# Tiles of gathered rows moved from GpSimd's queue to matmuls and to single-row loads by SyncE

## The chip, the cores and the metric

The kernel runs on one core of a Trainium2 chip. The metric is the device time of one launch in microseconds. The times shown are of three runs; the profile is one further execution. TensorE does the matmuls, VectorE (DVE), ScalarE (ACT) and GpSimd (POOL) the rest, and SyncE (SP) only issues DMAs. The engines run side by side and wait for one another through semaphores.

## The reference

Four graph layers follow each other on 6250 nodes with 64 features and 206,250 edges, sorted by their target `dst`:

```python
x = layernorm(x + L0(x))                  # attention, softmax over the edges of a target
x = layernorm(x + L1(x, edge_attr_32))    # messages x_t[src] * mlp(edge_attr)
x = layernorm(x + L2(x, edge_attr_64))    # attention with edge features
def agg(v): return segment_sum(v[src], dst) + v
x = layernorm(x + agg(relu(agg(x) @ W1 + b1)) @ W2 + b2)
```

Every layer needs the rows `v[src]` of its edges and sums by `dst`. The last layer does so twice (its second sum is taken after the product with W2, on 64 columns).

## The kernel before

There are five passes over the edges: pass 1 is the attention, pass 2 the gated messages (`B0` in the code), pass 3 the second attention, passes 4 and 5 the two sums of the last layer (`G0`, `G1`). A tile is 128 edges, one on each partition; a group is 8 tiles (`GROUP`), and there are 1612 tiles in 202 groups. Passes 2, 4 and 5 are also cut into 25 spans of 8 groups (`SPAN`), and two groups are left over. In each pass a tile's rows `v[src]` are brought to SBUF, and TensorE multiplies the tile with its one-hot matrix of targets (`reduce`, L1063); VectorE adds the eight results of a group to two accumulators (`add_sums`, L1477).

The rows of most tiles are fetched by GpSimd, one indirect DMA a tile (`gather_gated`, L673, and `gather_gin`, L696), into four slots of eight tiles (`gin_rows`). GpSimd may use a slot again when the group in it has been used: in pass 2 after the product with the edge's vector (`message`), in passes 4 and 5 after the reduction (`reduced`).

Some tiles of a span are not fetched but multiplied out. The table of nodes stands in SBUF in three bfloat16 parts (`parts_of`), as 49 blocks (`BLOCKS`) of 128 nodes. SyncE lays the edges' codes out as one line on all partitions (`line`, L603 and L525), ScalarE makes block numbers of it (`block_numbers`, L616 and L881), and for each of the 49 blocks a 0/1 matrix of the line's edges is written (`choose` by VectorE, L1722 and L1607; in passes 4 and 5 two of seven blocks by ScalarE's `pick`, L627 and L632). TensorE multiplies every block's matrix with the block's parts (L1379, L1280) and sums over the blocks in PSUM. ScalarE's `high` and VectorE's `join` add the three parts. The matrices stand in a ring of 14. In pass 2 five tiles of a span come about so (`SOME`), in passes 4 and 5 nine (`WIDE`): the eight of the span's last group and the first of the next group. All this is made during seven of the eight groups of the span, 7 blocks in each, by code that every engine runs in its own written order; semaphores alone tie the engines together. TensorE in passes 4 and 5 does, for each group, `blocks` and then the group's reduction; the last group of a span has no blocks and waits for `join`.

SyncE's order is written out too. In pass 2 it is one load of edge features a group (L474), two groups ahead, and one code line a span. In passes 4 and 5 it is one code line a span and nothing else. In pass 1 it loads, for each group, eight windows of `q_table` at addresses that it reads into registers (L511, L513, L514).

Of the kernel before, what the change touches and what calls it, by code (L numbers as in the profile page):

```python
# [24 lines left out]
P = 128  # L25
GROUP = 8
# [3 lines left out]
SPAN = 8  # L30
RING = 14
WIDE = 9
BY_ACT = (2, 5)
SOME = 5
EPS = 1.0e-5
CHAIN2 = 4


def build_gnn(nc, x, src, dst, edge_attr_32, edge_attr_64,
# [8 lines left out]
    N, D = x.shape  # L48
# [61 lines left out]
    with ctx:  # L110
# [74 lines left out]
        def gathers(name):  # L185
# [12 lines left out]
        starts_in = sem("starts_in")  # L198
# [5 lines left out]
        parts_in = sem("parts_in")  # L204
# [3 lines left out]
        parts_back = sem("parts_back")  # L208
# [15 lines left out]
        K1 = sems("mlp1", "staged xt_ps xt hid_ps hid leaky proj_ps proj table")  # L224
        O1 = sems("out1", "staged acc_ps added")
        K2 = sems("kv2", "staged xt_ps xt proj_ps proj table")
        O2 = sems("out2", "staged acc_ps den mixed")
        M3 = sems("gin_mid", "staged xt_ps xt sum hid_ps hid proj_ps proj")
# [14 lines left out]
        row_gathered = [sem(f"row_gathered{s}") for s in range(4)]  # L243
        dense_sems = sems("dense", "ids parts line block chosen distance picked mm high joined rows")
# [71 lines left out]
        chosen = big[:, at_ring:at_ring + (RING - 2) * ED // 2].bitcast(bf16).rearrange("p (n e) -> p n e", e=ED)  # L316
        chosen_last = [edge_in[:].rearrange("p u k f -> p (u k f)")[:, 0:ED // 2].bitcast(bf16),
                       window[:].rearrange("p u k f -> p (u k f)")[:, P:P + ED // 2].bitcast(bf16)]
        assert at_ring + (RING - 2) * ED // 2 <= BIGW - NPAD
        edge_words = edge_t[:].rearrange("p u k f -> p (u k f)")  # L320
        zeros = edge_words[0:1].bitcast(bf16)[:, 0:6 * D]
        distance = edge_words[:, 3 * D:3 * D + ED // 2].bitcast(bf16).rearrange("p (k e) -> p k e", e=P)
        lane = window[:].rearrange("p u k f -> p (u k f)")[:, 0:1]
        number = window[:].rearrange("p u k f -> p (u k f)")[:, 1:1 + BLOCKS]
        dense = product[:].rearrange("p u k f -> p (u k) f")[:, 0:WIDE + 1, :]
        line_all = onehot_t[:].rearrange("p u k e -> p (u k) e")[:, 0:WIDE, :]
        block_of = message[:].rearrange("p u k f -> p (u k f)")[:, 0:WIDE * (P + 2) // 2].bitcast(bf16).rearrange(
            "p (k e) -> p k e", e=P + 2)[:, :, 0:P]
        dense_ps = psum[:, 2:7, 0:6 * D].rearrange("p b (q f) -> p b q f", f=3 * D)
        assert WIDE == 2 * 5 - 1  # L330
# [117 lines left out]
        LINES_OUT = 16 * 5  # L448
        STORED = 16 * CHUNKS
# [17 lines left out]
        def load_edges(sp, C, edges, g, u):  # L467

            to = edge_in[:, u, :, :].rearrange("p k f -> p (k f)")[:, 0:GROUP * edges.shape[1]].rearrange(
                "p (k f) -> p k f", k=GROUP)  # L470
            if since(g, 2):
                sp.wait_ge(C["edge_ps"], g - 1)
            if not (isinstance(g, int) and g == LAST):
# [45 lines left out]
        def gated_dma(sp):  # L519
# [9 lines left out]
            def span(j, s):  # L529

                for r in range(SPAN):
                    load_edges(sp, B0, edge_attr_32, SPAN * j + r, r % 2)
                    if r == SPAN // 2 and not (isinstance(j, int) and j == SPANS - 1):
                        line(j + 1)
            line(0)
# [28 lines left out]
        def slot(t, s):  # L564

            n = (BLOCKS * s + t) % RING
            return chosen[:, n, :] if n < RING - 2 else chosen_last[n - RING + 2]
# [29 lines left out]
        def dense_lines(sp, G):  # L597

            def line(j, s):

                if not (isinstance(j, int) and j == 0):
                    sp.wait_ge(dense_sems["block"], turn_of(G) + j)
                sp.dma_start(line_all.rearrange("p k e -> p (k e)"),  # L603
                             code_line[bass.ds((j * SPAN + SPAN - 1) * EG, ED)].rearrange(
                                 "(a e) -> a e", a=1).to_broadcast([P, ED])).then_inc(dense_sems["line"], 16)
            loop_spans(sp, line)

        def dense_act(act, G):
# [11 lines left out]
            def pick(j, r, s):  # L620

                for t in range(STEP * r, STEP * (r + 1)):
                    if t % STEP in BY_ACT:
# [8 lines left out]
                        nc.scalar.activation(slot(t, s).rearrange("p (k e) -> p k e", e=P), distance, ACT.Relu,  # L632
# [19 lines left out]
            act.wait_ge(dense_sems["parts"], parts_of_pass(G))  # L652
# [24 lines left out]
        gated_each = [2 * GROUP, 2 * GROUP, 2 * GROUP, 2 * GROUP - SOME]  # L677
        gated_all = [SPANS * n + m for n, m in zip(gated_each, (GROUP, GROUP - (GROUPS * GROUP - TILES), 0, 0))]

        def gated_landed(j, r):  # L680

            return 16 * (gated_each[r % 4] * j + (gated_each[3] if r == SPAN - 1 else GROUP * (r // 4 + 1)))

        def gather_gin(pool, G, table):

            for g in range(GROUPS):
# [13 lines left out]
        def gin_landed(G, j, r):  # L700

            own = [(2 * GROUP - 1) * SPANS + GROUP, 2 * GROUP * SPANS + GROUP - (GROUPS * GROUP - TILES),
                   2 * GROUP * SPANS, GROUP * SPANS]
            before = gated_all[r % 4] + (0 if G is G0 else own[r % 4])
            each = [2 * GROUP - 1, 2 * GROUP, 2 * GROUP, GROUP][r % 4]
# [154 lines left out]
        def gated_act(act):  # L860
# [30 lines left out]
            def span(j, s):  # L891

                for r in range(SPAN):
# [5 lines left out]
                    hidden(SPAN * j + r + 1, (r + 1) % 2)  # L899
            features(0, 0)  # L900
# [451 lines left out]
        def gin_pe(pe, G):  # L1352
# [8 lines left out]
            def gathered_group(j, r, landed_now):  # L1361

                first_dense = r == 0 and not (isinstance(j, int) and j == 0)
                pe.wait_ge(row_gathered[r % 4], landed_now)
                group(SPAN * j + r, r % 2, lambda k: dense[:, GROUP, :] if first_dense and k == 0 else gin_rows[:, r % 4, k, :])

            def blocks(j, r, s):

                for t in range(STEP * r, STEP * (r + 1)):
# [4 lines left out]
                    if t == 0:  # L1374
                        for b in range((WIDE + 1) // 2):
                            nc.tensor.matmul(dense_ps[:, b].rearrange("p q f -> p (q f)"), zeros[:, 0:P], zeros,
                                             start=True, stop=False)
                    for q in range(WIDE):
                        mm = nc.tensor.matmul(dense_ps[:, q // 2, q % 2, :], slot(t, s)[:, q * P:(q + 1) * P],  # L1379
                                              parts_of[:, t, :], start=False, stop=t == BLOCKS - 1 and (q % 2 == 1 or q == WIDE - 1))  # L1380
                    mm.then_inc(dense_sems["mm"], 1)

            def span(j, s):

                for r in range(SPAN - 1):
                    blocks(j, r, s)
                    gathered_group(j, r, gin_landed(G, j, r))
# [99 lines left out]
        def mix_dve(dve, regs):  # L1487
# [66 lines left out]
            dve.wait_ge(parts_in, 16)  # L1554
# [32 lines left out]
        def gated_dve(dve, regs):  # L1587
# [51 lines left out]
            def span(j, s):  # L1639

                for r in range(SPAN):
# [58 lines left out]
        def gin_dve(dve, G, regs):  # L1700
# [43 lines left out]
            dve.wait_ge(dense_sems["parts"], parts_of_pass(G))  # L1744
            choose(0, 0, 0)
# [17 lines left out]
        def _(sp):  # L1763
# [19 lines left out]
            sp.dma_start(starts[:], start_line.rearrange("c p -> (c p)").rearrange("(a n) -> a n", a=1)).then_inc(starts_in, 16)  # L1783
            for n in range(2):
                sp.dma_start(nat_parts[:, n, :], part_line[0, P + n:P + n + PART_TILES * P].rearrange("(c e) -> c e", e=P)
                             ).then_inc(starts_in, 16)
# [8 lines left out]
            sp.wait_ge(starts_in, 48)  # L1795
            score_regs = [sp.alloc_register(f"sp_start{k}") for k in range(GROUP)]
            sp.wait_ge(K0["table"], 32 * CHUNKS)
            sp.dma_start(part_line_in, part_line[0:1, P - 1:P + PARTS + 1].to_broadcast([P, PARTS + 2])).then_inc(parts_in, 16)
            load_windows(sp, A0, score_regs, None)
            sp.wait_ge(parts_out, 16 * PART_TILES)  # L1800
            sp.dma_start(node_parts, part_sums.rearrange("(t p) f -> p t f", p=P)).then_inc(parts_back, 16)
            store_tables(sp, K1, 1)
            gated_dma(sp)
# [6 lines left out]
            dense_lines(sp, G0)  # L1810
# [4 lines left out]
            dense_lines(sp, G1)  # L1815
# [117 lines left out]
        def _(dve):  # L1933
# [42 lines left out]
            dve.wait_ge(starts_in, 48)  # L1976
# [61 lines left out]
            dve.wait_ge(parts_back, 16)  # L2038
# [131 lines left out]
```

## Time and profile before

| | |
|---|---|
| median of three runs | 10096.51 us (10095.67 to 10098.33) |
| profiled execution | 10098.67 us, span 10096.8 us |
| TensorE busy | 7802.1 us (77%) |
| VectorE busy | 6909.7 us (68%) |
| ScalarE busy | 3083.8 us (31%) |
| GpSimd busy | 7185.7 us (71%) |
| gathers of pass 2 (L673) | 1487, 1408.7 us busy |
| gathers of pass 4, of pass 5 (L696) | 1387 each, 1314.3 and 1319.9 us busy |

Busy shares are averages over five passes with different limits. A gather is 0.94 us of busy time and 0.3 us before the next, which the profile puts under "issue": the engine waited for nothing that it shows. SyncE has no busy time in the page; its DMA records stand in timelines as SPq. In a row of waits the columns are who waited, for whom, us in total, times and the longest; in a group of instructions they are the busy us, the mean ns of one, and the idle time before it with what ended it.

### The profile page before, as it was taken

The page shows a single profiled execution, that of the slowest core. Times are in us where ns is not written, and L with a number is a line of the kernel's source. Part 1 is how long each engine was busy: PE and PEld are TensorE (multiplying, and loading weights), DVE is VectorE, ACT ScalarE, POOL GpSimd, SP SyncE. Part 2 cuts the span into 40 slices and gives each one's busy share as a digit, 9 for nine tenths or more (in the row PEclk, how much of TensorE's full clock was granted, in tenths as well). Part 3 has the DMA queues.
Part 4 walks back from the last instruction along what each step waited for, and adds up shares of the span by engine and source line. Part 5 has one row for each costly group of instructions (what it writes and reads, how often), then busy time and mean ns, then how long its engine had stood idle before and what let it go on. Part 6 is the DMA issues. An engine that isn't in the chain of part 4 may idle for free.

```text
span 10096.8 us, 208642 instructions
## 1 busy us (share of the span) xinstructions
PE 7802.1 (77%) x62828; PEld 6998.4 (69%) x62828; DVE 6909.7 (68%) x17234; ACT 3083.8 (31%) x3983; POOL 7185.7 (71%) x7644
## 2 busy tenths in 40 slices
PE   5877777767878888767777767688888878888887
PEld 4766677655667676656666666577777767777776
DVE  4777777765777777766665666777777767777777
ACT  2222222212111111131111111355555535555554
POOL 4777777753777777757777777577777767777776
PEclk6677777766999999978888898799999979999998
DMA  5333333321222222234444444211111111111111
GB/s 109 79 80 79 80 80 79 79 48 36 46 46 48 46 47 46 42 86 103 104 103 103 104 104 104 65 37 37 35 38 38 35 34 35 37 37 36 37 37 31
DMA packets 1227573, 619.18 MB, mean 61 GB/s; under 512 B 1067729, under 2 KB 1096355, under 8 KB 1226676
## 3 DMA queue, kind: packets, MB, share of 16 engines
q0 software_dynamic: 241248, 352.27, 16.1%
q1 hardware_dynamic: 985556, 257.15, 11.5%
q8 instruction: 422, 6.91, 0.3%
q14 instruction: 347, 2.84, 0.1%
HBM read 587.74 MB, written 24.85 MB: 61 GB/s over the span
## 4 chain that ended last, share of the span: by engine, by line
POOL 63%; issue 23%; PE 6%; DVE 4%; DMA 3%; ACT 1%; DVEq 0%; SPq 0%; ACTq 0%; POOLq 0%
POOL work L721 26%; POOL work L696 23%; POOL work L673 14%; PE psum L1063 1%; PE psum L1379 1%; DMA work<-kv_table,src_idx 1%; DVE big L1423 0%; PE psum L1019 0%; ACT big L797 0%; PE psum L1037 0%; PE psum L1084 0%; PE psum L996 0%; DVE big L1477 0%; PE psum L1402 0%; PE psum L1178 0%
## 5 line engine op out<-in xcount | busy, mean ns | idle before, releaser
L721 POOL DMA_INDIRECT work<-kv_table,src_idx x3224 | 3042.2, 944 | 1141.5 <-issue 1017.7
L1477 DVE TENSOR_TENSOR acc<-acc,psum 64x128 f32 (+1 forms) x4040 | 1134.1, 281 | 1064.2 <-PE psum L1063 840.9
L673 POOL DMA_INDIRECT work<-xt_table,src_idx x1487 | 1408.7, 947 | 495.3 <-issue 451.6
L1379 PE MATMUL psum<-big 128*128 128x192 bf16 x18918 | 1686.8, 251 | 0.8 <-issue 0.6
L1379 PEld LDWEIGHTS psum<-big 128*128 128x128 bf16 x18918 | 1597.5, 100 | 90.9 <-issue 80.4
L696 POOL DMA_INDIRECT work<-y_table,src_idx x1387 | 1319.9, 952 | 434.6 <-issue 420.5
L696 POOL DMA_INDIRECT work<-x_table,src_idx x1387 | 1314.3, 948 | 432.9 <-issue 419.6
L1063 PE MATMUL psum<-onehot,work 128*64 128x128 f32 x6464 | 915.8, 302 | 545.1 <-DMA work<-y_table,src_idx 191.6
L1459 DVE TENSOR_TENSOR onehot<-psum,dst_rel 128x1024 f32<-128x1024 f32 x1010 | 1223.4, 1211 | 122.1 <-issue 78.3
L1063 PEld LDWEIGHTS psum<-onehot,work 128*64 128x64 f32 x6464 | 807.3, 153 | 626.7 <-issue 420.9
L1477 DVE TENSOR_TENSOR big<-big,psum 64x128 f32 (+1 forms) x4040 | 1135.0, 281 | 28.5 <-DVE acc L1477 25.1
L1037 PEld LDWEIGHTS psum<-work,onehot_t 128*128 128x128 f32 x6464 | 977.8, 239 | 217.0 <-issue 214.7
L1037 PE MATMUL psum<-work,onehot_t 128*128 128x64 f32 x6464 | 1005.4, 322 | 157.1 <-ACT onehot_t L916 142.0
L1722 DVE TENSOR_SCALAR big<-message 128x1152 bf16<-128x1152 bf16 x1576 | 1067.2, 736 | 0.2 <-DVE big L1759 0.2
L1043 PE MATMUL psum<-ident,onehot 128*128 128x128 f32 x3232 | 590.3, 342 | 470.8 <-DVE onehot L1459 459.8
L1063 PE MATMUL psum<-onehot,message 128*64 128x128 f32 (+1 forms) x6464 | 838.8, 286 | 129.9 <-DVE big L1477 129.5
L632 ACT ACTIVATE big<-edge_t,work 128x1152 bf16<-128x1152 bf16 x526 | 660.3, 1255 | 890.6 <-PE psum L1379 862.0
L1063 PEld LDWEIGHTS psum<-onehot,message 128*64 128x64 f32 (+1 forms) x6464 | 767.6, 147 | 217.3 <-DVE big L1477 173.1
L627 ACT ACTIVATE edge_t<-message,work 128x1152 bf16<-128x1152 bf16 x700 | 878.9, 1256 | 49.0 <-DVE big L1759 23.2
L1043 PEld LDWEIGHTS psum<-ident,onehot 128*128 128x128 f32 x3232 | 464.6, 174 | 582.9 <-DVE onehot L1459 515.8
L1084 PE MATMUL psum<-big,message 128*68 128x130 f32 x3232 | 610.6, 367 | 140.2 <-DVE big L1477 134.4
L1084 PEld LDWEIGHTS psum<-big,message 128*68 128x68 f32 x3232 | 554.7, 198 | 155.4 <-issue 150.3
(255 smaller groups left out, 9760.0 us busy)
## 6 DMA issues: line engine op xcount, KB each, us to landing
work<-q_table SPq DMA_DIRECT2D x3232, 32.0 KB
work<-kv_table,src_idx POOLq DMA_INDIRECT x3224
edge_in<-in_edge_attr_dram SPq DMA_DIRECT2D x201, 256.0 KB
onehot_t<-code_line SPq DMA_DIRECT2D x50, 576.0 KB
edge_in<-in_edge_attr_dram SPq DMA_DIRECT2D x201, 128.0 KB
work<-xt_table,src_idx POOLq DMA_INDIRECT x1487
work<-x_table,src_idx POOLq DMA_INDIRECT x1387
work<-y_table,src_idx POOLq DMA_INDIRECT x1387
```

The source lines that it names most:

```text
L627: nc.scalar.activation(distance, block_of, ACT.Abs, bias=number[:, t:t + 1], scale=-1.0).then_inc(dense_sems["distance"], 1)
L673: pool.indirect_dma_start(gin_rows[:, g % 4, k, :], None, xt_table, bass.IndirectOffsetOnAxis(src_idx[:, t:t + 1], 0)).then_inc(row_gather ...
L696: pool.indirect_dma_start(gin_rows[:, r % 4, k, :], None, table, bass.IndirectOffsetOnAxis(src_idx[:, t:t + 1], 0)).then_inc(row_gathered[ ...
L721: pool.indirect_dma_start(gathered_rows(u, width)[:, k, :], None, table, bass.IndirectOffsetOnAxis(src_idx[:, t:t + 1], 0)).then_inc(C["ga ...
L1037: last = nc.tensor.matmul(to[:, k * D:(k + 1) * D], onehot_t[:, u, k, :], window[:, u, k, :], start=True, stop=True)
L1043: last = nc.tensor.transpose(to[:, k // 4, k % 4 * P:(k % 4 + 1) * P], onehot[:, u, k, :], ident[:])
L1063: last = nc.tensor.matmul(to[0:width, k // 4, k % 4 * P:(k % 4 + 1) * P], of(k), onehot[:, u, k, :], start=True, stop=True)
L1084: last = nc.tensor.matmul(tile_sums(k)[0:A, :], message[:, u, k, :], coded[:, u, k, :], start=True, stop=True)
L1379: mm = nc.tensor.matmul(dense_ps[:, q // 2, q % 2, :], slot(t, s)[:, q * P:(q + 1) * P], parts_of[:, t, :], start=False, stop=t == BLOCKS ...
L1459: nc.vector.tensor_tensor(onehot[:, u, :, :], columns.unsqueeze(1).to_broadcast([P, GROUP, P]), dst_rel[:, bass.ds(g * GROUP, GROUP)].unsq ...
L1477: nc.vector.tensor_tensor(to, to, of(k)[0:width, 0:P], ALU.add).then_inc(C["added"], 1)
L1722: nc.vector.tensor_scalar(slot(t, s), block_of, float(t), None, ALU.is_equal).then_inc(dense_sems["chosen"], 1)
```

## The change

In passes 4 and 5 ten tiles of a span are multiplied out, not nine: `WIDE` is 10, and the tiles 0 and 1 of the next group are taken from the product. All matrices grow from 1152 to 1280 columns, and each block has ten matmuls. Two buffers of the ring move from other tensors into `big`; as the table that was stored from there must have left, VectorE's first `choose` and ScalarE's first `pick` of a pass wait for `stored`.

In passes 2, 4 and 5 the last tile of group 3 (`BY_ROW`) of every span but the first is fetched by SyncE, row by row. SyncE loads the tile's 128 source numbers to one partition (`row_numbers`), reads them into 16 registers at a time, and issues a DMA of one row of 64 elements for each (`fetch_rows`): eight loads of registers and 128 DMAs a span. They go into one of two buffers, `single_rows`, a span ahead. In passes 4 and 5 TensorE reads the buffer directly; in pass 2 ScalarE copies it to its place in `gin_rows`, and VectorE's product waits for that copy (`rows_put`). In pass 2 SyncE issues 16 rows behind each edge load from the second to the seventh of a span and 32 behind the eighth; in passes 4 and 5 all 128 behind the code line, and the line waits until the next numbers have landed.

```diff
@@ constants
-WIDE = 9
+WIDE = 10
+LINES = 5
+BY_ROW = 3
@@ SyncE
+        def is_by_row(g, k):
+            return SPAN <= g < SPANS * SPAN and g % SPAN == BY_ROW and k == GROUP - 1
...
+        def fetch_rows(sp, landed_now, table, regs, s, rows):
+            for at in range(len(regs) * rows[0], len(regs) * rows[1], len(regs)):
+                sp.load(regs, row_index[:, s, at:at + len(regs)])
+                for n in range(len(regs)):
+                    row = sp.snap(regs[n], min_val=0, max_val=N - 1)
+                    sp.dma_start(single_rows[at + n:at + n + 1, s, :], table[bass.ds(row, 1), :]).then_inc(landed_now[s], 16)
...
+                    if r == 0 and not last:
+                        if not (isinstance(j, int) and j < 2):
+                            sp.wait_ge(rows_put, j - 1)
+                        row_numbers(sp, j + 1, 1 - s)
+                    elif not last:
+                        if r == 1 and first:
+                            sp.wait_ge(K1["table"], 16 * CHUNKS)
+                        fetch_rows(sp, gated_rows_in, xt_table, regs, 1 - s, (r - 1, r if r < SPAN - 1 else SPAN))
...
+        def gin_dma(sp, G, table, regs):
...
+            def span(j, s):
+                last = isinstance(j, int) and j == SPANS - 1
+                if not last:
+                    if not (isinstance(j, int) and j < 2):
+                        sp.wait_ge(G["reduced"], SPAN * (j - 1) + BY_ROW + 1)
+                    row_numbers(sp, j + 1, 1 - s)
+                line(j, s, None if last else numbers_in(G, j + 1))
+                if isinstance(j, int) and j == 0:
+                    sp.wait_ge(stored, STORED if G is G0 else 2 * STORED)
+                if not last:
+                    fetch_rows(sp, gin_rows_in, table, regs, 1 - s, (0, P // len(regs)))
@@ GpSimd, pass 2 and passes 4, 5
-                    if t < TILES and not (g < SPANS * SPAN and g % SPAN == SPAN - 1 and k >= GROUP - SOME):
+                    if t < TILES and not is_by_row(g, k) and not (
+                            g < SPANS * SPAN and g % SPAN == SPAN - 1 and k >= GROUP - SOME):
...
-                    if t < TILES and not (g > 0 and r == 0 and k == 0):
+                    if t < TILES and not is_by_row(g, k) and not (g > 0 and r == 0 and k < WIDE - GROUP):
@@ ScalarE, pass 2
+                    if r == BY_ROW - 1 and not (isinstance(j, int) and j == 0):
+                        act.wait_ge(gated_rows_in[s], rows_fetched(B0, j, s))
+                        act.wait_ge(B0["message"], SPAN * j)
+                        nc.scalar.copy(gin_rows[:, BY_ROW % 4, GROUP - 1, :], single_rows[:, s, :]).then_inc(rows_put, 1)
@@ TensorE, passes 4, 5
+                    if later and r == 0 and k < WIDE - GROUP:
+                        return dense[:, GROUP + k, :]
+                    if later and r == BY_ROW and k == GROUP - 1:
+                        return single_rows[:, s, :]
...
+                if later and r == BY_ROW:
+                    pe.wait_ge(gin_rows_in[s], rows_fetched(G, j, s))
@@ VectorE, pass 2, passes 4, 5
+                    if r == BY_ROW and not (isinstance(j, int) and j == 0):
+                        dve.wait_ge(rows_put, j)
...
+            dve.wait_ge(stored, STORED if G is G0 else 2 * STORED)
             choose(0, 0, 0)
```

The order of SyncE in the loop over the spans of pass 4 is this before (L603 is the code line, ISA and REGISTER_ALU are work on registers):

```order
L660 UNCONDITIONAL_BRANCH
L660 ISA
L603 ISA
L603 DMA onehot_t<-code_line 128x1152
L602 REGISTER_ALU
L603 ISA
L603 DMA onehot_t<-code_line 128x1152
L660 REGISTER_ALU
L660 COMPARE_AND_BRANCH
```

and this after, down to the second of the first span's 128 rows (L539 are the row numbers, L651 the code line, L549 the load of 16 registers, L552 a row):

```order
L722 UNCONDITIONAL_BRANCH
L722 ISA
L539 ISA
L539 REGISTER_ALU
L539 DMA work<-in_src_dram 1x128
L648 REGISTER_ALU
L650 ISA
L651 ISA
L651 DMA onehot_t<-code_line 128x1280
L549 TENSOR_LOAD work
L551 ISA
L552 DMA work<-x_table 1x64
```

The code line now stands behind the row numbers, and the pair of L551 and L552 comes 128 times between one code line and the next, with L549 ahead of each 16.

In pass 4 TensorE's order opens so before (L1376 clears the PSUM banks, L1379 are the blocks, L1063 the reduction):

```order
L1376 MATMUL psum<-edge_t 128x384 x5
L1379 MATMUL psum<-big 128x192 x63
L1063 MATMUL psum<-onehot,work 64x128 x8
L1379 MATMUL psum<-big 128x192 x45
L1379 MATMUL psum<-big,edge_in 128x192 x9
L1379 MATMUL psum<-big,work 128x192 x9
L1063 MATMUL psum<-onehot,work 64x128 x8
```

and so after:

```order
L1453 MATMUL psum<-edge_t 128x384 x5
L1456 MATMUL psum<-big 128x192 x70
L1130 MATMUL psum<-onehot,work 64x128 x8
L1456 MATMUL psum<-big 128x192 x70
L1130 MATMUL psum<-onehot,work 64x128 x8
```

Seven blocks are 70 matmuls in place of 63 between two reductions, and the matrices all stand in `big`. GpSimd's order loses instructions and changes in nothing else: 1463 gathers of `xt_table` in place of 1487, and 1338 each of the two tables of passes 4 and 5 in place of 1387.

## Rows read from the trace of the kernel before

**Rows 1.** The page, the chain that ended last, by engine.

```profile
POOL 63%; issue 23%; PE 6%; DVE 4%; DMA 3%; ACT 1%; DVEq 0%; SPq 0%; ACTq 0%; POOLq 0%
```

**Rows 2.** Waits of POOL, 2440:4200 (pass 2), then 6700:8200 (pass 4); total, times, longest.

```profile
POOL work L673 <- DVE message L1625: 1.2, 4, 0.3
...
POOL work L696 <- PE psum L1063: 2.4, 8, 0.3
```

**Rows 3.** Waits of DVE in 2440:4200, of PE and DVE in 6700:8200.

```profile
DVE message L1625 <- DMA work<-xt_table,src_idx: 429.4, 152, 4.7
...
PE psum L1063 <- DMA work<-x_table,src_idx: 155.1, 75, 2.9
PE psum L1063 <- DVE big L1477: 67.7, 22, 3.6
...
DVE onehot L1459 <- issue: 26.7, 9, 3.1
```

**Rows 4.** Busy us: PE, PEld, DVE, ACT, POOL; then PEclk, DMA share, GB/s.

```profile
2440.00:4200.00 1760.00, 1438.19 (x13035) 1226.32 (x13035) 1297.03 (x3373) 232.37 (x455) 1330.30 (x1411) 0.96 0.26 47
...
6700.00:8200.00 1500.00, 1261.92 (x12540) 1172.09 (x12539) 1068.29 (x2384) 810.16 (x657) 1133.82 (x1202) 0.93 0.18 36
```

**Rows 5.** Timeline about a span's end in pass 4: start us, length us, instruction.

```profile
7061.14 1.96 PE L1063 MATMUL psum<-onehot,work 128*64 128x128 f32 x16 [1.20 <-DMA work<-x_table,src_idx]
...
7071.09 7.03 PE L1379 MATMUL psum<-big 128*128 128x192 bf16 x63
7078.04 1.96 PE L1063 MATMUL psum<-onehot,work 128*64 128x128 f32 x16
...
7085.24 1.96 PE L1063 MATMUL psum<-onehot,work 128*64 128x128 f32 x16
7087.13 5.37 PE L1379 MATMUL psum<-big 128*128 128x192 bf16 x63
7092.43 1.96 PE L1063 MATMUL psum<-onehot,work 128*64 128x128 f32 x16
...
7099.95 1.96 PE L1063 MATMUL psum<-onehot,work 128*64 128x128 f32 x16 [0.25 <-DMA work<-x_table,src_idx]
...
7118.38 1.25 ACT L616 ACTIVATE message<-onehot_t,work 128x1152 bf16<-128x1152 f32 x1 [10.19 <-DVE big L1722]
```

**Rows 6.** Groups of instructions by line and shape: the comparisons, ACT's picks, ACT's numbers.

```profile
L1722 DVE TENSOR_SCALAR big<-message 128x1152 bf16<-128x1152 bf16 x1576 | 1067.2, 736 | 0.2 <-DVE big L1759 0.2
L627 ACT ACTIVATE edge_t<-message,work 128x1152 bf16<-128x1152 bf16 x700 | 878.9, 1256 | 49.0 <-DVE big L1759 23.2 <-ACT message L616 2.3
...
L1607 DVE TENSOR_SCALAR big<-work 128x640 bf16<-128x640 bf16 x1225 | 495.4, 470 | 0.2 <-issue 0.2
...
L881 ACT ACTIVATE work<-work 128x640 bf16<-128x640 f32 x25 | 20.7, 828 | 67.9 <-DVE big L1607 67.9
```

**Rows 7.** SyncE: timeline of windows in pass 1, then records of L514 and L511 (ns).

```profile
1014.28 4.01 SPq L514 DMA_DIRECT2D work<-q_table  x8
...
L514 SPq DMA_DIRECT2D work<-q_table x3232: 332/333/3938, 126.4 to 6422.9; - x191
...
L511 SPq TENSOR_LOAD <-starts x404: 520/525/740, 125.5 to 6417.9; - x135
```

**Rows 8.** SyncE: the 1x42 load (timeline), the 1x1664 load and the 106x64 load (records).

```profile
12.19 0.23 SPq L1767 DMA_DIRECT2D acc<-in_src_dram  x1
...
L1783 SPq DMA_DIRECT2D starts<-start_line x1: 257/257/257, 112.2 to 112.2; - x1
...
L1773 SPq DMA_DIRECT2D nodes<-in_x_dram x1: 296/296/296, 30.3 to 30.3; - x1
```

**Rows 9.** Issues of DMAs (last: us to landing), then the code line and ACT's reading of it.

```profile
q_table<-big SPq DMA_DIRECT2D x26, 128.0 KB, 2.4
...
L603 SPq DMA_DIRECT2D onehot_t<-code_line x2: 341/424/506, 6502.0 to 6507.4; - x2
L616 ACT ACTIVATE message<-onehot_t,work x1: 1257/1257/1257, 6506.1 to 6506.1; 128x1152 bf16<-128x1152 f32 x1
```

More of the change, by code:

```diff
@@ L243, in build_gnn @@
         row_gathered = [sem(f"row_gathered{s}") for s in range(4)]
+        gated_rows_in = [sem(f"gated_rows_in{s}") for s in range(2)]
+        gin_rows_in = [sem(f"gin_rows_in{s}") for s in range(2)]
+        rows_put = sem("rows_put")
         dense_sems = sems("dense", "ids parts line block chosen distance picked mm high joined rows")
@@ L472, in load_edges @@
                 sp.wait_ge(C["edge_ps"], g - 1)
+            if numbers is not None:
+                sp.wait_ge(lines_in, numbers)
             if not (isinstance(g, int) and g == LAST):
@@ L529, in span @@
             def span(j, s):
+                last = isinstance(j, int) and j == SPANS - 1
+                first = isinstance(j, int) and j == 0
                 for r in range(SPAN):
-                    load_edges(sp, B0, edge_attr_32, SPAN * j + r, r % 2)
-                    if r == SPAN // 2 and not (isinstance(j, int) and j == SPANS - 1):
+                    load_edges(sp, B0, edge_attr_32, SPAN * j + r, r % 2,
+                               numbers_in(B0, j + 1) if r == 1 and not last else None)
+                    if r == SPAN // 2 and not last:
                         line(j + 1)
+                    if r == 0 and not last:
[6 more added lines that the diff above has]
+                        fetch_rows(sp, gated_rows_in, xt_table, regs, 1 - s, (r - 1, r if r < SPAN - 1 else SPAN))
             line(0)
@@ L595, in slot_b, with line @@
             return chosen_b[:, (BLOCKS * s + t) % RING, :]
-        def dense_lines(sp, G):
-            def line(j, s):
+        def gin_dma(sp, G, table, regs):
+            def line(j, s, numbers):
                 if not (isinstance(j, int) and j == 0):
                     sp.wait_ge(dense_sems["block"], turn_of(G) + j)
+                if numbers is not None:
+                    sp.wait_ge(lines_in, numbers)
                 sp.dma_start(line_all.rearrange("p k e -> p (k e)"),
@@ L605, in line @@
                                  "(a e) -> a e", a=1).to_broadcast([P, ED])).then_inc(dense_sems["line"], 16)
-            loop_spans(sp, line)
+            def span(j, s):
+                last = isinstance(j, int) and j == SPANS - 1
+                if not last:
[7 more added lines that the diff above has]
+                    fetch_rows(sp, gin_rows_in, table, regs, 1 - s, (0, P // len(regs)))
+            loop_spans(sp, span)
         def dense_act(act, G):
@@ L651, in dense_act @@
             block_numbers(0)
-            act.wait_ge(dense_sems["parts"], parts_of_pass(G))
+            act.wait_ge(dense_sems["chosen"], chosen_before(G) + 1)
+            act.wait_ge(stored, STORED if G is G0 else 2 * STORED)
             pick(0, 0, 0)
@@ L1359, in group, with gathered_group, rows_at @@
                 reduce(G, u, bank[0], D, rows)
-            def gathered_group(j, r, landed_now):
-                first_dense = r == 0 and not (isinstance(j, int) and j == 0)
+            def gathered_group(j, r, landed_now, s=0):
+                later = not (isinstance(j, int) and j == 0)
+                def rows_at(k):
+                    if later and r == 0 and k < WIDE - GROUP:
+                        return dense[:, GROUP + k, :]
+                    if later and r == BY_ROW and k == GROUP - 1:
+                        return single_rows[:, s, :]
+                    return gin_rows[:, r % 4, k, :]
                 pe.wait_ge(row_gathered[r % 4], landed_now)
-                group(SPAN * j + r, r % 2, lambda k: dense[:, GROUP, :] if first_dense and k == 0 else gin_rows[:, r % 4, k, :])
+                if later and r == BY_ROW:
+                    pe.wait_ge(gin_rows_in[s], rows_fetched(G, j, s))
+                group(SPAN * j + r, r % 2, rows_at)
             def blocks(j, r, s):
@@ L1374, in blocks @@
                     if t == 0:
-                        for b in range((WIDE + 1) // 2):
+                        for b in range(WIDE // 2):
                             nc.tensor.matmul(dense_ps[:, b].rearrange("p q f -> p (q f)"), zeros[:, 0:P], zeros,
```

89 lines of the change are left out of this document (50 added, 39 removed).

## The prediction

> **What bounds the kernel now.** I read the chain that ended last, then each engine's waits in pass 2 and in pass 4, then the spacing of the gathers, then SyncE's records. The chain is GpSimd's gathers and the time between them: 63% and 23% of the span [rows 1]. In steady pieces of passes 2 and 4 GpSimd waits for somebody for 1.2 and 2.4 us only [rows 2]; its other idle time lies before each gather and has no releaser, the issue share of the chain. The others wait for it: in pass 2 VectorE waits 429 us of 1760 for gathered rows, in pass 4 TensorE 155 us of 1500 [rows 3]. So these passes last as long as GpSimd issues. The spacing is 1760/1411 = 1.247 us in pass 2 and 1500/1202 = 1.248 us in pass 4 [rows 4]. A span of pass 2 has 59 gathers, 73.6 us; one of passes 4 and 5 has 55, 68.6 us.
>
> **What is removed.** Pass 2 loses one gather in each of spans 1 to 24: 24 x 1.247 = 29.9 us. Passes 4 and 5 lose those 24 and one more in each group that opens a span from group 8 to group 200, 25 of them: 49 each, 98 x 1.248 = 122.3 us. Together 152.2 us. The new spans of GpSimd are 58 x 1.247 = 72.3 us and 53 x 1.248 = 66.1 us. All of the gain is there if nobody else needs longer than these.
>
> **TensorE in passes 4 and 5.** Added: 49 matmuls of 192 columns a span. A run of 63 takes 5.30 us, from 7087.13 to the reduction at 7092.43, so 84 ns each, 4.1 us a span [rows 5]. Today it waits in 1500 us, or 21.9 spans, 155.1 us for gathers and 67.7 us for VectorE at a span's end [rows 3]: 7.1 and 3.1 us a span. Pure bookkeeping gives 68.6 - 7.1 + 4.1 = 65.6 us against 66.1. From the rows without waiting there is more room: one group's blocks and reduction take 7.2 us (7085.24 to 7092.43), so 7.8 with a tenth column block; seven of those are 54.6. The end of the span, from the reduction at 7061.14 over to the first block at 7071.09, is 9.95 us, of which the first 2.0 are counted already: 8.0 us. That is 62.6 us. The difference is clock: after the wait the first 63 matmuls take 6.95 us, not 5.30 [rows 5], and the granted clock over the piece is 0.93 of full, a mixture of the levels 2.4 and 1.2 GHz [rows 4]. Fewer waits should leave more of it at the upper level. I take 63, hidden with 3 us to spare; the bounds are 62.6 and 65.6, and 69.7 if all the added matmuls ran at 168 ns.
>
> **VectorE and ScalarE.** VectorE's comparison takes 470 ns at 640 columns and 736 at 1152, so 802 at 1280; 35 a span add 2.3 us. A ScalarE activation takes 828 ns at 640 and 1256 at 1152, so 1363; the 28 of the picks and the one of the line add 3.1 us a span [rows 6]. They are busy 1068 and 810 us of 1500 [rows 4], 49 and 37 us of a span. With 51 and 40 of 66 us both are hidden behind GpSimd. Pass 2 gets one ScalarE copy of 64 columns a span, a tenth of the smallest activation above, and its rows are asked for a span ahead: nothing; without that cover VectorE's group 3 would wait for it. The first picks' new wait for the stored table costs nothing either, since the gathers wait for the same table.
>
> **SyncE is where it is decided.** A row costs two short register instructions, the DMA record and the gaps. The windows of q_table are issued by the same instructions: eight in 4.01 us with records of 333 ns, so they follow at (4.01 - 0.33)/7 = 0.525 us, and all but the record is 192 ns [rows 7]. No row of before shows a one-row load of 64 elements with a register. The two DMAs on one partition that load from HBM without registers have records of 230 ns (1x42) and 257 ns (1x1664); one over 106 partitions has 296 [rows 8]. I take 250 ns, by these nearest rows; the bounds are 230 and the window's 333. So a row is 0.442 us, and 128 are 56.6 us, between 54.0 and 67.2. Eight loads of registers at 525 ns [rows 7] and a gap, say 0.60, are 4.8. The line and the numbers are 0.9 at the window's price, waiting until the numbers have landed 2.4 (a store of q_table [rows 9]), the loop's jump 1.2 a span (VectorE's idle time without releaser, 26.7 us in 21.9 spans [rows 3]). That is 65.9 us in passes 4 and 5, against 66.1. In pass 2 eight edge loads at the window's price (4.2 us) come on top: 70.1 against 72.3. It fits, by a hair.
>
> Queued behind the rows there: in pass 2 the edge loads, which SyncE today issues as soon as TensorE has freed the buffer, two groups before use. The longest burst is 32 rows, 15.4 us, against two groups of 9 us less landing: just enough, and the next span's first group has no rows. In passes 4 and 5 the code line is queued: it may leave when group 3 is reduced (7101.9) and is wanted by ScalarE at 7118.4 [rows 5]; it took 4.1 us to land (6502.0 to 6506.1 [rows 9]), the numbers 2.4. With 0.9 for both issues there are 9 us to lose once in a pass, and only then does each us of SyncE count in full.
>
> The Trainium skill speaks against the 4.8 us: "DMA: Bandwidth & Descriptors", section Latency and other measured facts, gives a load into registers a floor of about 600 ns. The trace shows 525 for eight registers, and no run here shows sixteen. By the page's figure the span of SyncE would be 0.6 us longer, 66.5.
>
> **The sum.** 10098.7 us is the profiled execution, 2.2 above the median. 10096.5 - 152.2 = 9944; I add 6 us, 0.12 a span, for three engines that now stand within some us of each other and can't always wait for the same one. Forecast 9950.
>
> **Rivals.** (a) SyncE becomes the bound, slower. If a row record takes as long as a window's, 333 ns, SyncE needs 128 x 0.525 + 9.3 = 76.5 us in passes 4 and 5, 10.4 over GpSimd: 24 x 10.4 - 9 = 241 a pass. In pass 2 it needs 80.7, 8.4 over: 24 x 8.4 - 16 (the lead of the edge loads, two groups less landing) = 186. 482 + 186 - 152 = 516 slower, 10,610. The gain is gone when passes 4 and 5 are late by 3.5 us a span, 2 x (24 x 3.5 - 9) = 150, which is a record of about 279 ns. For it: 128 rows back to back, which no row shows, sixteen registers a load, and 296 ns for 106 partitions. Against it: the one-partition loads at 230 and 257 ns [rows 8]. The skill has a rule on this side, "DMA: Bandwidth & Descriptors", section Why a DMA increments its semaphore by 16 and not by 1: where a DMA uses fewer than 16 engines, the issuing sequencer writes the missing semaphore steps itself. No run here shows how many engines a DMA used; the records fall with the partitions, 333, 296, 230 to 257 ns, which does not look like such a charge.
> (b) The same a little: SyncE 1 to 3 us over. 2 us over in passes 4 and 5 costs 2 x (48 - 9) = 78 and nothing in pass 2: 10,030.
> (c) TensorE is the bound at the low clock: 1.5 us a span over GpSimd, 48 x 1.5 = 72: 10,020. For it: 84% busy and a mean clock of 0.93 [rows 4]. Against it: groups without waits that need 7.2 us.
> (d) The cut gathers give nothing, because rows arrive by the same DMA engines. They are busy 0.18 to 0.26 [rows 4]; this is nearly excluded. 10,096.
>
> **How the numbers follow.** Forecast 0.56, (a) 0.18 (with all degrees that end slower), (b) 0.14, (c) 0.08, (d) and what cancels 0.04. 0.2%, 20 us, is what a measurement tells from no change. Faster: 0.56 + 0.14 + 0.08 = 0.78, less 0.02 for the upper ends of (b) and (c); same 0.06; slower 0.18. The range runs from 9930, all terms at their good end, to 10,100; the likeliest case alone is 9935 to 9985.
>
> **What would show it.** After the change: 1463, 1338 and 1338 gathers, still 1.25 us apart, with almost no wait for others. SyncE's row record near 250 ns, and SyncE waiting for a reduction each span of passes 4 and 5. TensorE's waits for gathers at some 3 us a span. I am wrong if ScalarE's line numbers wait for the code line, if TensorE waits for the fetched rows, if VectorE waits for their copy, or if GpSimd waits for reductions.

## The result and the profile after

The changed kernel takes 10,036.85 us (median of four runs, 10,034.7 to 10,047.01) against 10,096.09 before (also of four): ratio 0.9943, 95% interval 0.9926 to 0.9960. It is faster by 59 us where 146 were forecast. The profiled execution is 10,038.59 us, its span 10,036.8.

The page's chain that ended last, by engine and by line:

```profile
SPq 31%; POOL 29%; issue 24%; PE 8%; DVE 4%; DMA 3%; ACT 1%; DVEq 0%; ACTq 0%; POOLq 0%
POOL work L784 26%; SPq L552 20%; SPq L549 6%; SPq L551 3%; POOL work L736 3%; PE psum L1456 2%; PE psum L1130 1%; DMA work<-kv_table,src_idx 1%; DMA work<-in_src_dram 1%; SPq L481 1%; PE psum L1104 0%; PE psum L1151 0%; DVE big L1500 0%; PE psum L1086 0%; PE psum L1063 0%
```

A third of the chain is now SyncE's instructions: the rows (L552), the loads of registers (L549), the register work (L551).

A stretch of pass 4 in the columns of [rows 4] (busy us of PE, PEld, DVE, ACT and POOL, then the granted clock of TensorE, the DMA share and GB/s), then the waits of ScalarE, TensorE, GpSimd and SyncE in 6650:8150 (us in total, times, longest):

```profile
6650.00:8150.00 1500.00, 1331.09 (x13694) 1247.22 (x13692) 1123.99 (x2398) 878.21 (x661) 1106.29 (x1173) 0.92 0.18 38
```

```profile
ACT message L677 <- DMA onehot_t<-code_line: 250.4, 22, 15.5
...
PE psum L1130 <- DVE big L1554: 164.6, 22, 11.8
...
PE psum L1130 <- DMA work<-x_table,src_idx: 0.4, 1, 0.4
...
POOL work L759 <- PE psum L1130: 48.2, 39, 5.1
...
SPq L651 <- DMA work<-in_src_dram: 19.5, 21, 1.3
```

TensorE no longer waits for gathers (0.4 us against 155 in [rows 3]); GpSimd now waits for TensorE. At the other end stands ScalarE, which waits once a span for the code line. And SyncE, which issues that line, waits for nothing but the landing of its own row numbers, never for a reduction. Those 19.5 us of 1500 are all of its waiting: it is the engine with almost no idle time. Its records, us from the start and length in the timeline, then ns (least/median/most) of the load and of the row:

```profile
7017.43 0.36 SPq L651 DMA_DIRECT2D onehot_t<-code_line  x1
7019.19 63.19 SPq L552 DMA_DIRECT2D work<-x_table  x128
```

```profile
L549 SPq TENSOR_LOAD <-work x576: 1141/1227/1404, 2426.6 to 9888.4; - x192
...
L552 SPq DMA_DIRECT2D work<-x_table x3072: 224/225/289, 6474.6 to 8108.5; - x192
```

A row's record is 225 ns, less than any bound I gave, but a load of 16 numbers takes 1.227 us, not 0.6. The chain in order of time shows the spacing (start, length), first of rows within a sixteen, then of the loads:

```profile
7000.31 0.23 SPq L552
7000.73 0.23 SPq L552
...
7034.11 1.23 SPq L549
7035.51 0.26 SPq L552
...
7042.04 1.23 SPq L549
7043.47 0.26 SPq L552
7043.89 0.34 issue
...
7050.32 1.23 SPq L549
```

Rows follow each other at 0.415 us. Sixteen rows and their load take 7.93 or 8.28 us, the longer with 0.34 us of idle time that nothing releases. The issues of the code line in three successive spans, 66.8 us apart, and one pair of spans farther apart, 70.0:

```profile
6539.48 0.37 SPq L651 DMA_DIRECT2D onehot_t<-code_line  x1
...
6606.27 0.36 SPq L651 DMA_DIRECT2D onehot_t<-code_line  x1
...
6673.10 0.36 SPq L651 DMA_DIRECT2D onehot_t<-code_line  x1
...
7906.73 0.36 SPq L651 DMA_DIRECT2D onehot_t<-code_line  x1
...
7976.78 0.36 SPq L651 DMA_DIRECT2D onehot_t<-code_line  x1
```

The loop's body holds two spans, and in the loop intervals of about 66.8 and of about 70.1 take turns; I put the longer one down to the jump back, which the trace doesn't show. So SyncE's span is 68.4 us on average, GpSimd's would be 66.1. How ScalarE, VectorE and TensorE hang on it is seen at the end of a span, in timelines of the four engines (SyncE's first), and in VectorE's waits for ScalarE's copy in 6650:8150:

```profile
7084.15 0.36 SPq L651 DMA_DIRECT2D onehot_t<-code_line  x1
...
7088.43 1.36 ACT L677 ACTIVATE message<-onehot_t,work 128x1280 bf16<-128x1280 f32 x1 [8.46 <-DMA onehot_t<-code_line]
...
7095.53 0.68 ACT L701 COPY work<-psum 128x640 f32<-128x640 f32 x1
...
7091.41 3.73 DVE L1801 TENSOR_SCALAR big<-message 128x1280 bf16<-128x1280 bf16 x5
7096.24 0.82 DVE L1809 TENSOR_TENSOR work<-work,psum 128x640 f32<-128x640 f32 x1 [1.10 <-ACT work L701]
...
7100.85 3.05 PE L1130 MATMUL psum<-onehot,work 128*64 128x128 f32 x16 [4.42 <-DVE big L1554]
...
DVE work L1809 <- ACT work L701: 47.0, 22, 2.6
```

The line is issued at 7084.15, and ScalarE reads it at 7088.43. Its picks and then its copy `high` (L701) stand behind that reading in its order, so `high` starts at 7095.53. VectorE's join (L1809) waits for `high`, and TensorE's last reduction waits for what VectorE does after the join. VectorE's first comparisons of the next span (7091.41) stand ahead of the join; they do not wait in this span, but in 14 of 22 they wait for the line numbers too, 40.3 us in all.

Where the time went, by the first gathers of each pass (us; the last column is from the first gather of pass 5 to the end of the span):

| kernel | pass 2 | pass 3 | pass 4 | pass 5 |
|---|---|---|---|---|
| before | 1969.1 | 2112.1 | 1799.4 | 1793.6 |
| changed | 1939.6 | 2109.7 | 1788.3 | 1775.4 |
| forecast, by its terms | 1939.2 | 2112.1 | 1738.2 | 1732.4 |

Pass 2 gave its 29.9 us nearly in full (29.5). Passes 4 and 5 gave 11 and 18 us in place of 61 each.

### The profile page after: what moved, and what is told of

Same layout as the page of the kernel before. It is cut to its first block, busy times and chain, and to the rows that moved or that the text cites. A ratio compares the mean times of both kernels' runs of the same rounds, so it can differ in the third digit from the quotient of the medians.

```text
span 10036.8 us, 242157 instructions
## 1 busy us (share of the span) xinstructions
PE 7913.5 (79%) x65278; PEld 7167.0 (71%) x65278; DVE 7026.5 (70%) x17234; ACT 3237.5 (32%) x4007; POOL 7069.4 (70%) x7522
## 4 chain that ended last, share of the span: by engine, by line
SPq 31%; POOL 29%; issue 24%; PE 8%; DVE 4%; DMA 3%; ACT 1%; DVEq 0%; ACTq 0%; POOLq 0%
POOL work L784 26%; SPq L552 20%; SPq L549 6%; SPq L551 3%; POOL work L736 3%; PE psum L1456 2%; PE psum L1130 1%; DMA work<-kv_table,src_idx 1%; DMA work<-in_src_dram 1%; SPq L481 1%; PE psum L1104 0%; PE psum L1151 0%; DVE big L1500 0%; PE psum L1086 0%; PE psum L1063 0%
## 5 line engine op out<-in xcount | busy, mean ns | idle before, releaser
L1456 PE MATMUL psum<-big 128*128 128x192 bf16 x24500 | 2140.8, 250 | 9.4 <-issue 9.3
L1456 PEld LDWEIGHTS psum<-big 128*128 128x128 bf16 x24500 | 2052.9, 99 | 94.3 <-issue 86.9
L736 POOL DMA_INDIRECT work<-xt_table,src_idx x1463 | 1385.9, 947 | 488.5 <-issue 444.8
L759 POOL DMA_INDIRECT work<-y_table,src_idx x1338 | 1273.7, 952 | 452.4 <-issue 399.5
L759 POOL DMA_INDIRECT work<-x_table,src_idx x1338 | 1267.9, 948 | 454.6 <-issue 395.5
L1801 DVE TENSOR_SCALAR big<-message 128x1280 bf16<-128x1280 bf16 x1750 | 1299.3, 804 | 76.2 <-ACT message L677 70.0
L693 ACT ACTIVATE big<-edge_t,work 128x1280 bf16<-128x1280 bf16 x700 | 953.4, 1362 | 795.0 <-PE psum L1456 748.4
L1130 PE MATMUL psum<-onehot,work 128*64 128x128 f32 x6464 | 877.6, 294 | 364.2 <-DVE big L1554 343.4
L1130 PEld LDWEIGHTS psum<-onehot,work 128*64 128x64 f32 x6464 | 773.3, 148 | 433.6 <-DVE big L1554 320.6
L688 ACT ACTIVATE edge_t<-message,work 128x1280 bf16<-128x1280 bf16 x700 | 953.4, 1362 | 54.0 <-DVE big L1801 29.3
```

Of the source, the lines that this page charges most:

```text
L736: pool.indirect_dma_start(gin_rows[:, g % 4, k, :], None, xt_table, bass.IndirectOffsetOnAxis(src_idx[:, t:t + 1], 0)).then_inc(row_gather ...
L759: pool.indirect_dma_start(gin_rows[:, r % 4, k, :], None, table, bass.IndirectOffsetOnAxis(src_idx[:, t:t + 1], 0)).then_inc(row_gathered[ ...
L1130: last = nc.tensor.matmul(to[0:width, k // 4, k % 4 * P:(k % 4 + 1) * P], of(k), onehot[:, u, k, :], start=True, stop=True)
L1801: nc.vector.tensor_scalar(slot(t, s), block_of, float(t), None, ALU.is_equal).then_inc(dense_sems["chosen"], 1)
```

## The experiments

Two theories. **S:** SyncE's queue of 68.4 us a span is the bound of passes 4 and 5, through the code line that stands in it behind the rows. **T:** the tenth column block has made TensorE, with VectorE and ScalarE, the bound at that pace, and SyncE only looks busy. The first four ran on one chip (before: 10,113.1 us there), the last four on another (before: 10,093.54). Ratios to before are what is compared. The tables of passes are of one profiled run each, and in e1, e3 and e4 that run was the fastest, 12, 20 and 7 us under its median.

**e1, no rows in passes 4 and 5.**

```diff
-                    if t < TILES and not is_by_row(g, k) and not (g > 0 and r == 0 and k < WIDE - GROUP):
+                    if t < TILES and not (g > 0 and r == 0 and k < WIDE - GROUP):
...
-                    row_numbers(sp, j + 1, 1 - s)
-                line(j, s, None if last else numbers_in(G, j + 1))
-                if isinstance(j, int) and j == 0:
-                    sp.wait_ge(stored, STORED if G is G0 else 2 * STORED)
-                if not last:
-                    fetch_rows(sp, gin_rows_in, table, regs, 1 - s, (0, P // len(regs)))
+                line(j, s, None)
```

> Passes 4 and 5 keep the ten multiplied tiles, but SyncE fetches no rows in them; GpSimd has 54 gathers a span there, 67.4 us. Pass 2 as in the changed kernel. Theory S (SyncE's queue of 68.4 us a span holds the code line back, and with it ScalarE, VectorE and TensorE): ScalarE's wait for the code line is gone, the passes run at 67.4 us, and the time is 29.9 + 50 x 1.248 = 92 us under before: 10,004, some 33 us faster than the changed kernel although 48 gathers more are made. Theory T (the tenth column block makes TensorE, with VectorE and ScalarE, the bound at 68 us): GpSimd still waits for reductions, and the time stays at 10,037 or above it.

Measured: 10,019.75 us, ratio 0.9911 (0.9895 to 0.9926); 92 us of 10,096 would be 0.9909. Waits of TensorE, ScalarE and SyncE in 6650:8150:

```profile
ACT message L669 <- DVE big L1789: 193.9, 22, 11.1
...
PE psum L1122 <- DMA work<-x_table,src_idx: 79.5, 51, 2.2
...
SPq L651 <- ACT message L669: 1402.2, 21, 70.1
```

48 gathers more, and faster than the changed kernel. The two intervals touch at 0.9926, but the passes bear it out: 1771.7 and 1764.6 us against 1788.3 and 1775.4. TensorE with ten column blocks waits for gathers again. This is S; T is out, since the tenth block is in this kernel.

**e2, eight numbers a load.**

```diff
-            row_regs = [sp.alloc_register(f"sp_row{k}") for k in range(2 * GROUP)]
+            row_regs = [sp.alloc_register(f"sp_row{k}") for k in range(GROUP)]
...
-                        fetch_rows(sp, gated_rows_in, xt_table, regs, 1 - s, (r - 1, r if r < SPAN - 1 else SPAN))
+                        fetch_rows(sp, gated_rows_in, xt_table, regs, 1 - s, (2 * r - 2, 2 * r if r < SPAN - 1 else 2 * SPAN))
```

> The changed kernel, but SyncE reads 8 row numbers a load, not 16: 16 loads a span. The window loads of pass 1 took 0.525 us for 8 registers, the loads of 16 took 1.23. Theory S: 16 rows cost 2 x 0.59 in place of 1.29 us, 0.1 less, so 0.9 us a span and 24 x 0.9 x 2 = 43 us in all: 9994. If a load is a fixed cost whatever it loads, it is slower: 8 x 0.59 = 4.7 us more a span, 10,260. Theory T: 10,037, no change.

Measured: 10,262.61 us, ratio 1.0148 (1.0132 to 1.0163). The load and the issues of the code line:

```profile
L549 SPq TENSOR_LOAD <-work x1152: 703/781/952, 2421.4 to 10119.6; - x192
```

```profile
7405.80 0.37 SPq L651 DMA_DIRECT2D onehot_t<-code_line  x1
7475.84 0.36 SPq L651 DMA_DIRECT2D onehot_t<-code_line  x1
7548.51 0.37 SPq L651 DMA_DIRECT2D onehot_t<-code_line  x1
```

My 0.525 us was wrong here as it was in the prediction: a load of eight takes 0.781. Sixteen of them are 2.7 us a span more than eight loads of 1.227, with the gaps 3; SyncE's span goes from 68.4 to (70.0 + 72.7)/2 = 71.4, and pass 4 from 1788.3 to 1862.7 us, 74 us, where 24 x 3.0 = 72. So each us of SyncE counts once a span, a second time for S. Pass 2 lost 76 us as well (2015.7): there SyncE is the bound too as soon as it gets 3 us more. The 10,260 expected for a load of fixed cost is near the measured time by luck: it had 4.7 us a span in two passes, and it was 3 in three.

**e3, the code line one span earlier in SyncE's order.**

```diff
-                line(j, s, None if last else numbers_in(G, j + 1))
+                if isinstance(j, int) and j == 0:
+                    line(j, s, None)
+                if not last:
+                    line(j + 1, s, numbers_in(G, j + 1))
```

> The changed kernel, but in passes 4 and 5 the code line of a span is issued one span earlier in SyncE's order, ahead of the rows of the same span; nothing else changes. SyncE still has 68.4 us of work a span. Theory S: the line has 62 us of lead, the rows 36 (from the line numbers at the end of span j-1 to group 3 of span j+1, less 68), and SyncE slides by 24 x 2.3 = 55 us in a pass, so 19 us are lost in place of 46: 54 us faster, 9983, and now TensorE waits for the fetched rows late in the pass, no longer ScalarE for the line. Theory T: 10,037.

Measured: 9963.24 us, ratio 0.9853 (0.9838 to 0.9868), 149 us of 10,096 where the sum said 152. SyncE is as slow as in the changed kernel, the line's issues here 69.9 and 67.1 us apart, but nobody waits for the line in 6650:8150:

```profile
6668.62 0.36 SPq L651 DMA_DIRECT2D onehot_t<-code_line  x1
6738.52 0.37 SPq L651 DMA_DIRECT2D onehot_t<-code_line  x1
6805.57 0.36 SPq L651 DMA_DIRECT2D onehot_t<-code_line  x1
```

```profile
ACT message L680 <- DVE big L1804: 170.4, 22, 8.9
...
PE psum L1133 <- DVE big L1557: 79.7, 25, 3.9
PE psum L1133 <- DMA work<-x_table,src_idx: 42.9, 29, 2.3
...
POOL work L762 <- PE psum L1133: 1.5, 5, 0.3
```

The 19 us a pass that I expected to lose at the rows did not come. My 36 us of lead were too few: SyncE starts the pass's rows at 6469.99 without waiting for line numbers, and the last rows of the pass are issued by 8102.8, just ahead of their reduction at 8104.11:

```profile
8039.32 63.48 SPq L552 DMA_DIRECT2D work<-x_table  x128
```

```profile
8104.11 1.93 PE L1133 MATMUL psum<-onehot,work 128*64 128x128 f32 x16 [0.72 <-issue]
```

By these numbers SyncE slid by 24 x 2.3 = 55 us through the pass and arrived on time to within a us; one span more would have shown, as I reckon. This is the fastest of the four runs (9942.9 us); whether the rows came late in the others is not recorded.

**e4, both.** The edits of e2 and e3.

> Both edits together. Theory S: SyncE slides 24 x 1.4 = 34 us, under the 36 of lead, so that passes 4 and 5 run at GpSimd's 66.1 us a span to the end: 92 us faster than the changed kernel, 9945. Theory T: 10,037. Between them, if TensorE stands close behind: GpSimd waits for reductions in a good part of the spans and the time is 9960 to 10,000.

Measured: 10,178.64 us, ratio 1.0065 (1.0051 to 1.0079). The expected 9945 fell with the price of a load: SyncE slides 24 x 5.3 = 127 us, far over the lead, and pass 2 loses its 72 us as in e2. But the place of the wait is the one that e3 was expected to have, at the rows (waits of TensorE in 8000:8300):

```profile
PE psum L1133 <- DMA work<-x_table: 15.4, 3, 8.7
```

Pass 4 is 1813.5 us, 49 better than e2 with the same loads, and 72 worse than e3: the slide of 127 us less the 55 that e3 had free. Over the whole pass (6546:8360) TensorE waits 66.4 us for fetched rows, in 12 spans, and ScalarE 3.4 us, once, for the code line.

**e5, 32 numbers a load in passes 4 and 5, the changed kernel's order.**

```diff
-            row_regs = [sp.alloc_register(f"sp_row{k}") for k in range(2 * GROUP)]
-            gated_dma(sp, row_regs)
+            row_regs = [sp.alloc_register(f"sp_row{k}") for k in range(4 * GROUP)]
+            gated_dma(sp, row_regs[0:2 * GROUP])
```

> The changed kernel with its own order, but in passes 4 and 5 SyncE reads 32 row numbers a load, 4 loads a span in place of 8 (pass 2 keeps 16). The loads measured 0.781 us for 8 numbers and 1.227 for 16, so 0.335 + 0.056 a number, 2.12 us for 32. Theory S: 4 x 2.18 = 8.7 us in place of 8 x 1.29 = 10.3, SyncE's span is 66.8 us, 0.7 over GpSimd's 66.1; 24 x 0.7 - 9 = 8 us are lost a pass in place of 46, 76 us faster than the changed kernel: 9961. Theory T (engines behind the tenth column block are the bound): 10,037.

Measured: 9947.95 us, ratio 0.9855 (0.9840 to 0.9870). The line's issues are now 65.1 and 68.0 us apart, 66.6 on average:

```profile
7000.02 0.36 SPq L651 DMA_DIRECT2D onehot_t<-code_line  x1
...
7065.12 0.36 SPq L651 DMA_DIRECT2D onehot_t<-code_line  x1
...
7133.09 0.36 SPq L651 DMA_DIRECT2D onehot_t<-code_line  x1
```

ScalarE still waits 210.9 us in 6650:8150 for the line, but this costs nothing: GpSimd waits 1.8 us there. Pass 4 is 1740.9 us and pass 5 1738.1. The bare price of four loads in place of eight, 1.8 us a span, was worth 47 us in pass 4 and 37 in pass 5. By the ratio the time is 9950 where S had 9961: the 0.5 us a span by which SyncE is still over GpSimd cost next to nothing.

**e6, the line ahead and 32 numbers a load in all three passes.** The edits of e3 and e5, and in pass 2:

```diff
-                    elif not last:
+                    elif not last and r % 2 == 1:
...
-                        fetch_rows(sp, gated_rows_in, xt_table, regs, 1 - s, (r - 1, r if r < SPAN - 1 else SPAN))
+                        fetch_rows(sp, gated_rows_in, xt_table, regs, 1 - s, (r // 2, r // 2 + 1))
```

> The code line one span earlier in SyncE's order and 32 numbers a load, in pass 2 too (there 32 rows behind every second edge load). Candidate for the best version. Theory S: SyncE has no say any more in the three passes; GpSimd is the bound with 72.3 and 66.1 us a span. With the line ahead alone the gain was already 149 of 152 us, so this gives at most a few us more: 0.985 of before, 9944 in the terms of the prediction. If the loads of 32 cost more than the line through 8 and 16 says, or their bursts hold up the edge loads of pass 2, it is slower than with the line ahead alone.

Measured: 9944.05 us, ratio 0.9853 (0.9838 to 0.9868). It beats both kernels, and is not told apart from e3 and e5. The load of 32 takes 2.107 us:

```profile
L549 SPq TENSOR_LOAD <-work x288: 2047/2107/2190, 2417.7 to 9794.7; - x144
```

**e7, no rows in pass 2.**

```diff
-                        fetch_rows(sp, gated_rows_in, xt_table, regs, 1 - s, (r - 1, r if r < SPAN - 1 else SPAN))
...
-                    if t < TILES and not is_by_row(g, k) and not (
+                    if t < TILES and not (
...
-                        act.wait_ge(gated_rows_in[s], rows_fetched(B0, j, s))
-                        act.wait_ge(B0["message"], SPAN * j)
-                        nc.scalar.copy(gin_rows[:, BY_ROW % 4, GROUP - 1, :], single_rows[:, s, :]).then_inc(rows_put, 1)
```

> The changed kernel without the fetch by rows in pass 2: all 24 tiles go back to GpSimd there, ScalarE's copy and VectorE's wait for it are gone. Passes 4 and 5 as in the changed kernel. If the forecast's 29.9 us for pass 2 came in whole, this is 30 us slower than the changed kernel, 10,067 (ratio to before 0.997). If pass 2 was held by SyncE too, the loss is smaller, down to 10,040.

Measured: 10,059.91 us, ratio 0.9966 (0.9954 to 0.9979). Against the changed kernel's 0.9943 that is 23 us; the intervals overlap, but pass 2 in the trace is 1968.4 us against 1939.6, 28.8 us. Passes 4 and 5 are as in the changed kernel (1785.4, 1776.1).

**e8, every load twice.** It did not test what it was to test.

```diff
                 sp.load(regs, row_index[:, s, at:at + len(regs)])
+                if landed_now is gin_rows_in:
+                    sp.load(regs, row_index[:, s, at:at + len(regs)])
```

> The changed kernel, but in passes 4 and 5 every load of 16 row numbers is done twice; the computation is the same. Theory S: 8 more loads of 1.29 us a span are 10.3 us, and since SyncE is the bound already all of it counts: 24 x 10.3 x 2 = 495 us slower than the changed kernel, 10,530. Theory T, or a SyncE queue that is only close to the bound: less, since the waits of the others cover a part.

Measured: 10,027.51 us in one run. The trace has 384 loads in passes 4 and 5, as many as the changed kernel; the first of each pair, whose registers nobody reads, did not run. It is one more run of the changed kernel, and nothing follows for S or T; e2 gave the dose in its place.

The passes of the experiments, as in the table above:

| kernel | pass 2 | pass 4 | pass 5 |
|---|---|---|---|
| e1 no rows in 4, 5 | 1941.6 | 1771.7 | 1764.6 |
| e2 8 a load | 2015.7 | 1862.7 | 1851.5 |
| e3 line ahead | 1937.2 | 1741.1 | 1735.7 |
| e4 line ahead, 8 a load | 2011.7 | 1813.5 | 1810.2 |
| e5 32 a load | 1940.7 | 1740.9 | 1738.1 |
| e6 line ahead, 32 a load | 1939.3 | 1740.6 | 1735.1 |

## Why the prediction was wrong

- **Bound before, and the gathers removed: right.** Pass 2 gave 29.5 of 29.9 us; with SyncE out of the way (e3, e5, e6) pass 4 gave 58 to 59 and pass 5 56 to 59 of 61.2 each. e6 takes 9944.05 us against 10,093.54, which is 149.5 us of the 152.2; the 6 us that I had added were not needed.
- **TensorE: right to about 1 us.** I took 63 us a span, 3 below GpSimd. In e3 it waits 42.9 us in 22.7 spans for gathers, 1.9 us each, and the groups without a wait take 7.77 us (from the reduction at 8080.00 to the one at 8087.77), the 7.8 that the sum had. Rival (c) fell with e1.
- **VectorE and ScalarE: right.** 802 and 1363 ns were forecast, 804 and 1362 measured:

```profile
L1801 DVE TENSOR_SCALAR big<-message 128x1280 bf16<-128x1280 bf16 x1750 | 1299.3, 804 | 76.2 <-ACT message L677 70.0
L693 ACT ACTIVATE big<-edge_t,work 128x1280 bf16<-128x1280 bf16 x700 | 953.4, 1362 | 795.0 <-PE psum L1456 748.4
```

- **SyncE's span: the step that failed, 65.9 us forecast, 68.4 measured.** The term that was mis-sized is "eight loads of registers at 525 ns and a gap, say 0.60, are 4.8": they are 8 x 1.29 = 10.3. I took the row of a load of eight registers for one of sixteen, and gave it no upper bound, though I named the sixteen registers as a point for rival (a). Twice the row would have been 9.2 us and would have put SyncE at 70, over GpSimd. The other terms: rows 53.1 in place of 56.6 (a row each 0.415 us, its record 225 ns, not 250), numbers, wait and line 2.2 in place of 3.3, the jump 1.6 in place of 1.2, and some 1.4 us of short stops among the rows that I had not. They sum to 68.6. The load was short by 5.5 us, and the row, too dear by 3.5, hid most of that: with both known, the sum would have been 67.9, over GpSimd's 66.1. The lone DMA records of 230 and 257 ns were the right neighbours for the row.
- **What it costs: right in kind.** Rival (b), 2 us over in passes 4 and 5, was priced at 10,030 by 2 x (24 x 2 - 9); the measured 2.3 us gives 2 x 46 = 92, and on the 9944 without added us 10,036. The two passes lost 50 and 43 against the forecast. The place was the one named, ScalarE's line numbers waiting for the code line. The measured time lies between the likeliest case and the far end of the range, and it is (b) that came in, not the forecast. What I got wrong is the weight: 0.14 for a case that needed only 2 us on a sum of eight terms with 0.2 us of room. Errors of 1 us a term were to be expected, and the forecast had no right to 0.56.
- **Pass 2: the time right, by luck; SyncE's span wrong.** The sum gave SyncE 70.1 us a span there against GpSimd's 72.3. The row numbers are loaded once a span, and two spans take 147.2 us:

```profile
3009.96 0.25 SPq L539 DMA_DIRECT2D work<-in_src_dram  x1
...
3157.16 0.25 SPq L539 DMA_DIRECT2D work<-in_src_dram  x1
```

  That is 73.6 us a span, as over the whole pass (from 2423.07 to 4115.44 in 23 spans), so SyncE was over GpSimd by 1.3 in pass 2 as well and slid by some 30 us. GpSimd waits 1.2 us in 2440:4200 as before, but TensorE waits there for late edge loads:

```profile
PE psum L1306 <- DMA edge_in<-in_edge_attr_dram: 199.0, 58, 9.9
```

As I read it, the slots of gathered rows took the slide up to the end of the pass: GpSimd runs ahead into them, and VectorE waits 207.0 us for gathered rows in this stretch in place of 429.4. That the lead lasted just long enough is not something the prediction had worked out. e2 shows that 3 us a span more cost 76 us there.
- **The floor of a load.** The 0.60 us for a load was the row of 525 ns and a gap. By the Trainium skill, "DMA: Bandwidth & Descriptors", section Latency and other measured facts, a load into registers takes no less than about 600 ns. The loads of eight and of sixteen here (0.781 and 1.227 us) lie above that, the 525 of [rows 7] below. That rule names no growth with the number of registers, which was what counted: its span of 66.5 us was short by 1.9, mine by 2.5.

## What to carry to other kernels

A queue that is filled to within a few per cent of the bound decides by its worst-known term: price each kind of instruction at the size in which it will stand there, and where only another size was measured, scale it for the upper bound. What matters then is less the rate of a helper queue than what stands behind the bulk in it: the one short transfer that others wait for goes ahead of the bulk. A slide of 2.3 us a span over 24 spans was free here (e3), as the bulk itself had some 55 us of lead. Leads are counted from the start of the loop, where the helper runs ahead, and not only from the steady state.

## What the runs showed of the hardware

- A load into SyncE's registers grows with their number: 0.781 us for 8, 1.227 for 16, 2.107 for 32 (medians of e2, the changed kernel, e6), which a line of 0.055 us a number on top of 0.34 fits. The loads of 8 window numbers in passes 1 and 3 took 0.525 [rows 7]; why those are shorter was not tried.
- A DMA of one row of 64 elements at a register's address has a record of 225 ns, and within each sixteen they follow each other at 0.415 us. Over the 128 rows of a span (63.2 us with seven loads) no longer record shows, so there is no sign that the DMA queue filled. The longest record in pass 4 is 289 ns.
- 3072 such DMAs a pass did not slow GpSimd's gathers: their median is 944 ns, in the changed kernel as before.
